# Transformer layer on eight cores: residual products one by one, Q and K stacks loaded per head, inverse sums in two float32r parts, first slices of x issued by ScalarE

## The chip, the cores and the metric

The kernel runs on the 8 cores of one Trainium2 chip, with no exchange between cores. The metric is device time in microseconds (us) of the slowest core, from the first to the last instruction plus what the launch adds. Each core has TensorE (PE in the rows; PEld is its weight load), VectorE (DVE), ScalarE (ACT), GpSimd (POOL) and the sync engine (SP), which here issues every DMA. All run their own instruction streams and meet in semaphores.

## What is computed

One post-norm transformer layer in float32: `x = layernorm(x + attention(x))`, then `x = layernorm(x + ffn(x))`, for x of 4 x 1024 x 512. Attention has 16 heads of 32 and a causal mask. The feed-forward part transforms its input and its hidden values (width 2048) by a Walsh-Hadamard transform and signs. Cut to what matters:

```python
scores = where(causal, einsum(q / sqrt(32), k), -1e10)
out = einsum(softmax(scores), v).reshape(b, s, 512)
x = layernorm(x + out @ w_out)
h = fwht(x * SU_ug) / 64
h = silu(h @ W_gate.T * s_gate) * (h @ W_up.T * s_up)
y = fwht(h * SU_dp) / 64 @ W_down.T * s_down
x = layernorm(x + y)
```

## The kernel before

Two cores share a batch element. Each takes 512 of the 1024 queries (every second one, four tiles of 128 rows) and computes all keys and values for itself. Products that need float32 are made of float32r operands: a value is rounded to a high part by one engine, a low part is made by a subtraction on another, and three matmuls (high x high, high x low, low x high, the `PASSES`) stand for one.

**Start.** DVE zeroes a tile, PE runs nine warming matmuls, and SP issues for each of four 128-row slices first x (L359, 256 KB), then the q weights (L362 in two halves for slice 0, L364 after that), and then four slices of the k weights (L366). ACT loads the table of Exp (L588) and rounds x (L593); DVE rounds the q weights (L741, L746) and makes the low part of x (L736); POOL makes the low part of the weights (L505, L510). `by_slices` (L971) multiplies slice by slice as they arrive. The first matmul needs the whole of slice 0 of x and the first half of slice 0 of the q weights. Four jobs of q, eight of k and eight of v follow (L1030, L1033).

**Attention.** Scores and weighted values go through 40 tiles g, five for each pair of heads. In a tile PE makes row products for the maxima (`row_item`, L1004), the transposed scores (L1057, mask added at L1061), and three tiles later the product with v (L1075). Q and K parts go through DRAM and come back stacked in 96 rows per head: `load_pair` (L377) loads a pair of heads by six DMAs, for pairs 4 to 7, once a stack is free. `load_max` (L403) puts the maxima beside them. These loads stand in SP's stream between the stores of outputs; the weights `wd_raw[3]` and `wo_raw` are issued ahead of the loop (L454, L456).

**The sums.** v has a column of ones, so row 33 of a head's output holds its sums. ACT copies a finished pair from PSUM in two copies of 33 rows (`pair_out`, L615), SP stores it by four DMAs (`store_o`, L417 sums, L419 outputs), DVE inverts the sums of two pairs (`inverse`, L775), SP loads them into four rows (L427), and PE spreads them over 128 rows by a float32 matmul with `select` (L995); that is one row item, `("inverse", kt)`. DVE multiplies the outputs with it (L782, L862 for the last), ACT rounds, DVE or POOL makes the low part. kt runs from 0 to 3, four heads each. Items 2 and 3 stand at the end of attention.

**Between attention and the feed-forward part.** PE runs `product(t, k)` (L1096, three matmuls) for k = 0 to 2 over the four row tiles t, with item ("inverse", 3) before the last tile of k = 2. Then, for each half of the tiles, two residual products per tile (L1116, identity times the high and low part of x) and `product(t, 3)`. DVE in the meantime runs: low part of kt = 2 (L819), `residual_low(0)` (L849), `inverse(3)`, `residual_low(1..3)`, `mix(0)` (L845, sum and difference of a 512 KB block of up and gate weights), the last normalising (L862) and its low part (L867), `mix(1)`, then the statistics of each row tile (L884). ACT runs `high_wug(0)` and `high_wug(1)` (L627) before the square roots. POOL runs the low parts of two rotations (L561) ahead of the low parts of two weight blocks (L555). After that come normalising, transposes (L1130), the transform (L1138), and the feed-forward loop of 16 blocks (24 matmuls at L1168, a rotation at L1155), then the down projection (L1193) and the second norm.

## Time and profile before

| | us |
|---|---|
| median of 3 runs | 333.58 |
| lowest, highest of 3 runs | 329.94, 374.09 |
| the profiled execution | 329.61 |
| span of its slowest core (5) | 326.9 |
| spans of its other cores | 322.3 to 326.5 |

| engine | busy us of the span | share |
|---|---|---|
| PE | 311.9 | 96% |
| PEld | 230.5 | 71% |
| DVE | 178.1 | 55% |
| POOL | 177.9 | 54% |
| ACT | 141.1 | 43% |

The execution lasts 2.7 us longer than the span of its slowest core. Busy shares are averages over very unlike stretches. A row of the timeline merges a run of like instructions, with their start, their length and their count; in brackets stands the idle time of the engine just before and what ended it.

### The profile page before, as it was taken

How to read it: one execution, taken by the hardware profiler on the slowest of the kernel's cores; microseconds unless marked ns; L12 is line 12 of the kernel's file. 1: busy time of each engine (PE TensorE's matmuls, PEld its weight loads, DVE VectorE, ACT ScalarE, POOL GpSimd, SP SyncE). 2: the span in 40 equal slices, each digit the busy share in tenths (PEclk: the TensorE clock that was granted, in tenths of full speed). 3: DMA queues.
4: the chain of work that ended last, by engine and by line, in shares of the span. 5: the costliest groups of instructions: out<-in, count | busy, mean ns of one | idle time of the engine just before them, and what ended most of it. 6: DMA issues, size and time to landing. Idle time of an engine off the chain costs nothing.

```text
span 326.5 us, 4326 instructions; the slowest of 8 cores (322.3 to 326.9 us)
## 1 busy us (share of the span) xinstructions
PE 311.9 (96%) x1581; PEld 230.5 (71%) x1581; DVE 178.1 (55%) x368; ACT 141.1 (43%) x209; POOL 177.9 (54%) x89
## 2 busy tenths in 40 slices
PE   4899999999999999999997999999999999999993
PEld 1688888876565555555665888888888888888882
DVE  0743616788666656662297777465564552322265
ACT  2235621215545545578648564545435444122210
POOL 4616299939999999991045075674665750000000
PEclk9699999999999999999999999999999999999998
DMA  5969999998735670132321042321311000000002
GB/s 66 294 168 210 397 216 222 263 276 295 199 87 113 133 157 18 26 123 83 97 66 65 23 164 73 112 83 64 128 67 64 0 2 0 0 2 1 1 32 96
DMA packets 14829, 36.63 MB, mean 112 GB/s; under 512 B 3844, under 2 KB 4696, under 8 KB 13784
## 3 DMA queue, kind: packets, MB, share of 16 engines
q1 hardware_dynamic: 14808, 36.36, 40.3%
q8 instruction: 12, 0.20, 0.2%
q14 instruction: 9, 0.07, 0.1%
HBM read 26.80 MB, written 5.24 MB: 98 GB/s over the span
## 4 chain that ended last, share of the span: by engine, by line
PE 86%; DVE 7%; DMA 3%; ACT 1%; SPq 1%; issue 1%; DVEq 0%
PE psum L1168 27%; PE psum L1075 11%; PE psum L1193 11%; PE psum L1004 8%; PE psum L971 7%; PE psum L1033 7%; PE psum L1057 6%; PE psum L1030 3%; DMA raw<-in_wqkv 2%; PE psum L1155 2%; PE psum L1061 1%; PE psum L1138 1%; DVE x_own_res_lo L849 1%; PE psum L995 1%; DVE stats L884 1%; DVE wug_mixed L845 1%
## 5 line engine op out<-in xcount | busy, mean ns | idle before, releaser
L1168 PE MATMUL psum<-xt,wug_part 128*128 128x512 f32 x384 | 90.1, 390 | 0.0
L1168 PEld LDWEIGHTS psum<-xt,wug_part 128*128 128x128 f32 x384 | 72.1, 188 | 15.6
L555 POOL TENSOR_TENSOR wug_part<-wug_mixed,wug_part 128x1024 fp32r<-128x1024 f32 x16 | 39.2, 2455 | 45.0 <-ACT wug_part L627 45.0
L634 ACT ACTIVATE probs<-psum 128x1024 f32<-128x1024 f32 (+1 forms) x40 | 37.6, 940 | 34.8 <-PE psum L1061 34.6
L797 DVE CUSTOM_DVE_ANT_0 masked_rows<-psum,row_mask 128x256 f32<-128x256 f32 (+1 forms) x64 | 34.2, 557 | 17.5 <-PE psum L1004 16.3
L1193 PE MATMUL psum<-wd_hi,h_part 128*128 128x512 f32 (+1 forms) x136 | 39.9, 376 | 0.0
L1075 PE MATMUL psum<-probs,v_all 128*33 128x512 f32 (+7 forms) x256 | 38.4, 413 | 0.0
L1004 PE MATMUL psum<-k_stacks,q_stacks 96*128 96x512 f32 (+1 forms) x96 | 36.9, 413 | 0.1
L845 DVE TENSOR_TENSOR wug_mixed<-wug_raw 128x512 f32<-128x512 f32 x32 | 30.6, 999 | 0.3 <-POOL wug_part L555 0.3
L910 DVE SCALAR_TENSOR_TENSOR hidden<-psum,ws_ug,silu 128x512 f32<-128x512 f32 x16 | 12.0, 752 | 34.3 <-PE psum L1168 32.8
L561 POOL TENSOR_TENSOR rot_part<-wd_raw,rot_part 128x512 fp32r<-128x512 f32 x16 | 21.1, 1320 | 15.2 <-ACT rot_part L656 15.2
L539 POOL TENSOR_TENSOR wd_raw<-spare 128x1024 f32<-128x1024 f32 x12 | 28.7, 2414 | 0.4
L539 POOL TENSOR_TENSOR spare<-wd_raw 128x1024 f32<-128x1024 f32 x12 | 28.2, 2372 | 0.5
L801 DVE TENSOR_REDUCE neg_max<-psum 128x1 f32<-128x512 f32 x32 | 22.0, 691 | 11.8 <-PE psum L1004 11.8
L1193 PEld LDWEIGHTS psum<-wd_hi,h_part 128*128 128x128 f32 x136 | 25.1, 188 | 4.7
L1004 PEld LDWEIGHTS psum<-k_stacks,q_stacks 96*128 96x128 f32 x96 | 17.2, 189 | 12.5 <-DVE neg_max L797 4.2
L902 DVE TENSOR_TENSOR h_part<-hidden,h_part 128x512 fp32r<-128x512 f32 x16 | 12.7, 793 | 24.4 <-ACT h_part L697 24.4
L1033 PE MATMUL psum<-wv_part,x_part 128*128 128x512 f32 x96 | 26.0, 394 | 0.0
L1057 PEld LDWEIGHTS psum<-q_stacks,k_stacks 97*128 97x128 f32 x128 | 22.2, 189 | 5.2 <-issue 3.3
L1057 PE MATMUL psum<-q_stacks,k_stacks 97*128 97x448 f32 (+7 forms) x128 | 25.8, 313 | 0.0
L1193 PE MATMUL psum<-wd_lo,h_part 128*128 128x512 f32 (+1 forms) x68 | 25.6, 377 | 0.0
L703 ACT ACTIVATE silu<-psum,ws_ug 128x512 f32<-128x512 f32 x16 | 11.1, 691 | 32.4 <-PE psum L1168 32.4
(112 smaller groups left out, 423.6 us busy)
## 6 DMA issues: line engine op xcount, KB each, us to landing
wug_raw<-in_wug SPq DMA_DIRECT2D x16, 512.0 KB, 3.4
wd_raw<-in_wd SPq DMA_DIRECT2D x4, 1024.0 KB, 10.9
q_stacks<-q_parts SPq DMA_DIRECT2D x24, 128.0 KB, 3.8
k_stacks<-stage_k SPq DMA_DIRECT2D x24, 128.0 KB, 3.8
k_stacks<-k_parts SPq DMA_DIRECT2D x12, 256.0 KB, 5.0
q_parts<-stage_q SPq DMA_DIRECT2D x4, 512.0 KB, 11.0
k_parts<-stage_k SPq DMA_DIRECT2D x2, 1024.0 KB, 8.4
raw<-in_wqkv SPq DMA_DIRECT2D x7, 256.0 KB, 7.5
```

The lines of the kernel that those rows point to most:

```text
L539: nc.gpsimd.tensor_tensor(dst[:, :, col], src[:, :, 0], src[:, :, 1], op).then_inc(bf_done, 1)
L555: nc.gpsimd.tensor_tensor(wug[f % 3][1], mixed_of(f), words(wug[f % 3][0]), ALU.subtract).then_inc(wug_done, 1)
L634: nc.scalar.activation(probs[g % NP][:, 0:n], bank(2 * (g % 2), n), ACT.Exp, scale=SCALE).then_inc(exp_done, 1)
L797: mm = nc.vector.tensor_tensor_reduce(masked_rows[r][:, col:col + w], b[:, col:col + w], row_mask[:, BANK - w:], -1.0, -MASKED, ALU.add, A ...
L845: nc.vector.tensor_tensor(dst[:, :, :, col], src[:, :, :, 0], src[:, :, :, 1], op).then_inc(mix_done, 1)
L971: mm = nc.tensor.matmul(bank(JOB_BANKS[job]), w_part[w][wp][:, k, m * P:(m + 1) * P], x_part[xp][:, k, :, 0, :], start=(k == 0 and n == 0) ...
L1004: mm = nc.tensor.matmul(out[:, col:col + w], q[:, t * P:(t + 1) * P], k[:, k0:k0 + w], start=x == 0, stop=x == len(products) - 1)
L1033: mm = nc.tensor.matmul(out, x_part[xp][:, k, m, :, :].rearrange("p o g -> p (o g)"), w_part[2][wp][:, k, :], start=x == 0, stop=x == 11)
L1057: nc.tensor.matmul(out[:, col:col + w], ks[s][:, h4, kb * P:(kb + 1) * P], qs[s][:, h4, G * kb:QN], start=col % BANK == 0, stop=False)
L1075: mm = nc.tensor.matmul(psum[rows, b + q0:b + QN], v_all[:, kb, 2 * pair + one, :], probs[g % NP][:, col:col + w], start=kb == 0, stop=kb ...
L1168: mm = nc.tensor.matmul(bank(banks[f % 2]), wug[f % 3][wp][:, which, k, :], xt[xp][:, k, :], start=n == 0 and x == 0, stop=n == KT - 1 and ...
L1193: mm = nc.tensor.matmul(out, h_part[hp][f % 4][:, t * P:(t + 1) * P], wd[wp][:, w, f, :], start=(f == (FT - 4 if half == 1 else 0) and n = ...
```

## The change

It has seven parts.

1. x at the start: the four slices of x are issued by ACT, ahead of its table load, and SP issues only the weights.
2. The inverse sums of kt = 2 and 3: DVE makes a rounded copy and a remainder (128 x 16) after the reciprocal, SP loads both into eight rows, and PE multiplies with a float32r `select` of eight rows. One more small cast of `select` stands on DVE early on.
3. The last pair: ACT copies the even head and DVE the odd one, SP stores both rows of sums first (semaphore `last_sums`), and the reciprocal waits for those alone; the normalising waits for the outputs.
4. Order on DVE: `mix(0)` runs before the last pair's copy, `inverse(3)` before all four `residual_low`, and `mix(1)` after the last `inverse_std`. On ACT `high_wug(1)` moves behind the copies of `xt`; on POOL `low_wug(0)` moves ahead of the two rotations.
5. PE: residual products of tiles 0 and 1 come first, then `product(t, 3)` with the residual products of tiles 2 and 3 each just before their own.
6. Stacks of pairs 4 to 7: `load_head` issues six DMAs per head, twelve per pair, and the row products wait per head.
7. `wd_raw[3]` and `wo_raw` are issued at g = 13 and g = 18, inside the loop.

```diff
                 for k in range(KT):
-                    sp.dma_start(raw[0][:, k, :], io["xt"][0, :, k, :]).then_inc(xo_ld[k], 16)
...
+                for k in range(KT):
+                    act.dma_start(raw[0][:, k, :], io["xt"][0, :, k, :]).then_inc(xo_ld[k], 16)
                 load_table(ACT.Exp)
...
+                def load_head(h, row):
+
+                    rows = slice(row * DH, (row + 1) * DH)
                     for stacks, dram, part in ((qs, q_dram, (0, 0, 1)[row]), (ks, k_dram, (0, 1, 0)[row])):
+                        sp.dma_start(words(stacks[h // 4 % 2][rows, h % 4, :]), dram[part, h * DH:(h + 1) * DH, :]
+                                     ).then_inc(head_ld[h % 2][h // 2 % PAIRS], 16)
...
+                    if pair == PAIRED - 1:
+                        sp.wait_ge(last_out, 1)
+                        for one in range(2):
+                            sp.dma_start(sum_cols[1][(row0 + one) * DH:(row0 + one + 1) * DH, :],
+                                         o_out[1][one * ODD_HEAD + DH:one * ODD_HEAD + VW, :]).then_inc(last_sums, 16)
...
+                    for part in range(2):
+                        sp.dma_start(words(sums_parts[kt % 2][part * KT:(part + 1) * KT, :]),
+                                     words(inverse_part[kt % 2][part][:, :])).then_inc(inverse_ld[kt % 2], 16)
...
-                sp.wait_ge(bf_done, BUTTERFLY)
-                sp.dma_start(wd_raw[3], io["wd"][3]).then_inc(wd_ld[3], 16)
-                sp.wait_ge(consts_done, 1)
-                sp.dma_start(wo_raw, io["wout"]).then_inc(wo_ld, 16)
...
+                        for one in range(2):
+                            for row in range(3):
+                                load_head(2 * (pair + PAIRS) + one, row)
+                    if g == 2 * PER_PAIR + 3:
+                        sp.wait_ge(bf_done, BUTTERFLY)
+                        sp.dma_start(wd_raw[3], io["wd"][3]).then_inc(wd_ld[3], 16)
+                    if g == 3 * PER_PAIR + 3:
+                        sp.wait_ge(consts_done, 1)
+                        sp.dma_start(wo_raw, io["wout"]).then_inc(wo_ld, 16)
...
+                low_wug(0)
                 for r in rots_at(0):
                     low_rot(r)
-                low_wug(0)
...
-                high_wug(1)
...
                     nc.scalar.copy(xt[0][:, k, :], bank(k)).then_inc(xt_hi, 1)
+                high_wug(1)
                 load_table(ACT.Silu)
...
+                    if kt >= 2:
+                        dve.wait_ge(inverse_done, 3 * (kt - 2) + 3)
+                        nc.vector.tensor_copy(inverse_part[kt % 2][0][:, :], sum_cols[kt % 2]).then_inc(inverse_done, 1)
+                        dve.wait_ge(inverse_done, 3 * (kt - 2) + 4)
+                        nc.vector.tensor_tensor(inverse_part[kt % 2][1][:, :], sum_cols[kt % 2],
+                                                words(inverse_part[kt % 2][0][:, :]),
+                                                ALU.subtract).then_inc(inverse_done, 1)
...
+                row_item(AT[("inverse", 2, 0)])
+                dve.wait_ge(pv_done, NT - LAG)
+                mix(0)
+                dve.wait_ge(pv_done, NT)
+                dve.wait_ge(o_st[1], 128)
+                odd = slice(ODD_HEAD, ODD_HEAD + VW)
+                nc.vector.tensor_copy(o_out[1][odd, :], psum[odd, OUT_BANKS[1] * BANK:OUT_BANKS[1] * BANK + QN]
+                                      ).then_inc(last_out, 1)
+                o_low(2)
...
-                residual_low(0)
                 inverse(3)
-                for t in range(1, TT):
+                for t in range(TT):
                     residual_low(t)
-                dve.wait_ge(pv_done, NT)
-                mix(0)
...
-                mix(1)
...
                 inverse_std(TT - 1)
+                mix(1)
...
+                residual(0)
+                residual(1)
+                for t in range(TT):
+                    if t >= 2:
+                        residual(t)
+                    if t % 2 == 0:
+                        pe.wait_ge(o_split, 2 + t // 2)
+                    product(t, KT - 1).then_inc(y_full, 1)
```

## Rows read from the trace of the kernel before

**Rows 1.** The page: chain by engine; one group (busy, mean ns, idle before).

```profile
PE 86%; DVE 7%; DMA 3%; ACT 1%; SPq 1%; issue 1%; DVEq 0%
...
L555 POOL TENSOR_TENSOR wug_part<-wug_mixed,wug_part 128x1024 fp32r<-128x1024 f32 x16 | 39.2, 2455 | 45.0 <-ACT wug_part L627 45.0
```

**Rows 2.** The chain in order of time, core 5: start us, us, what.

```profile
10.03 23.91 PE psum L971 x96
...
155.79 1.05 PE psum L995 x2
...
159.17 0.58 ACT o_out L615
...
164.45 3.36 DVE x_own_res_lo L849 x3
...
169.82 0.76 DVE o_part L867 x2
170.58 1.21 DVE wug_mixed L845 x2
171.79 0.62 DVE stats L884
...
182.70 5.47 PE psum L1168 x24
```

**Rows 3.** Timeline of core 5 around the end of attention and the products.

```profile
159.05 7.77 PE L1096 MATMUL psum<-wo,o_part 128*128 128x512 f32 x33
161.63 0.68 DVE L849 TENSOR_TENSOR x_own_res_lo<-x_own,x_own_res_hi 128x512 fp32r<-128x512 f32 x1
162.16 0.57 SPq L419 DMA_DIRECT2D o_half<-o_out  x1
163.67 2.99 POOL L561 TENSOR_TENSOR rot_part<-wd_raw,rot_part 128x512 fp32r<-128x512 f32 x2 [14.73 <-ACT rot_part L656]
164.28 0.25 DVE L775 RECIPROCAL sum_cols<-sum_cols 128x16 f32<-128x16 f32 x1 [1.97 <-DMA o_half<-o_out]
166.75 1.12 PE L995 MATMUL psum<-sums,select 4*128 4x512 f32 x2
170.02 1.04 ACT L627 CAST wug_part<-wug_mixed 128x1024 fp32r<-128x1024 f32 x1
170.30 1.67 PE L1096 MATMUL psum<-wo,o_part 128*128 128x512 f32 x6 [0.60 <-DVE o_part L867]
174.76 0.69 DVE L884 BATCH_NORM_STATS2 stats<-psum 128x6 f32<-128x512 f32 x1
```

**Rows 4.** Timeline of core 5 at the start: issues and first uses.

```profile
0.74 0.39 SPq L359 DMA_DIRECT2D raw<-in_xt  x1
1.19 0.88 SPq L362 DMA_DIRECT2D raw<-in_wqkv  x2
3.06 3.67 SPq L359 DMA_DIRECT2D raw<-in_xt  x1
8.34 0.62 ACT L593 CAST x_part<-raw 128x512 fp32r<-128x512 f32 x1 [6.11 <-DMA raw<-in_xt]
9.68 0.29 DVE L741 CAST wq_part<-raw 128x256 fp32r<-128x256 f32 x1 [8.54 <-DMA raw<-in_wqkv]
```

**Rows 5.** The chain in order of time of core 1, span 322.4 us.

```profile
6.65 21.64 PE psum L971 x94
```

**Rows 6.** DMA of core 5, 40 slices of 0 to 36 us: GB/s.

```profile
GB/s 0 0 20 91 57 73 56 84 42 71 312 257 184 285 312 205 178 234 364 355 221 75 20 36 109 273 382 228 294 332 339 309 283 256 205 370 411 382 403 405
```

**Rows 7.** Timeline of core 5, SP's queue in the attention loop.

```profile
84.16 0.42 SPq L382 DMA_DIRECT2D k_stacks<-k_parts  x1
118.53 0.70 SPq L403 DMA_DIRECT2D q_stacks<-neg_row  x1
151.34 0.63 SPq L427 DMA_DIRECT2D sums<-sum_cols  x1
```

**Rows 8.** Timeline of core 5, PE in the attention loop.

```profile
125.80 0.64 PE L1057 MATMUL psum<-q_stacks,k_stacks 97*128 97x512 f32 x2
```

## What the change does to the time

> **What bounds the kernel now.** I began with the spans of the cores and took core 5, the slowest. The page's chain puts 86% of the span on PE [rows 1], so a saving counts only where PE stands still or does work that is dropped. The chain in order of time [rows 2] shows two such places. One is the start: PE's first product starts at 10.03 us, and the 96 products of L971 take 23.91 us. On core 1 the same work, apart from two matmuls, takes 21.64 us and ends at 28.29 us [rows 5]; on core 5 it ends at 33.94. The other is 164.45 to 182.70 us, where the chain leaves PE for DVE: residual low parts, `mix(0)`, the last low part of the outputs, `mix(1)`, then the statistics. Between them and from 182.70 us on PE is the chain, in blocks of 24 matmuls in 5.47 us, and nothing in the change shortens those. So I timed the two places instruction by instruction [rows 3, 4] and looked at SP's queue for parts 6 and 7 [rows 7, 8].
>
> **Part 2, the select product.** In float32 it costs 1.05 us on the chain [rows 2], for kt = 2 and again for kt = 3. A float32r matmul of 512 columns costs PE 7.77/33 = 0.24 us in a run of 33 [rows 3]; only the contraction is shorter here, eight rows. So 1.05 - 0.24 = 0.81 us is saved each time if the sums are there. For kt = 2: the issue of the old load is at 151.34 us [rows 7]; two further 128 x 16 operations on DVE, bounded above by the reciprocal's 0.25 us [rows 3], put the first of two issues at 151.84 and the second at 152.5. From issue to use a small DMA took 2.1 us (162.16 to 164.28) [rows 3], so it lands at 154.6, and PE wants it at 155.79 [rows 2]. The margin is 1.2 us, and the 0.81 us is gained: the products with v behind it move forward. PE then starts `product` at 159.05 - 0.81 = 158.24 instead.
>
> **Part 3, the last sums.** With both copies beginning at about 158.4 us and 0.6 us each (ACT's took 0.58 [rows 2]; DVE's copy of 33 x 512 isn't in the trace, its nearest rows are its 128 x 512 operations from PSUM or SBUF at 0.68 to 0.69 [rows 3], so between 0.3 and 0.7), SP issues the two rows of sums at 159.05 and 159.6 us. They land at 161.7. Reciprocal and two small operations: 0.75 us at most, 162.45. Two issues of 0.63 us, the second at 163.1; use at 165.2. PE reaches item ("inverse", 3) at 166.75 - 0.81 = 165.94 us. Again it finds it ready, with 0.7 us to spare. Before, PE did not wait there either, so part 3 gives nothing by itself; it frees DVE of a late reciprocal.
>
> **Part 4, DVE.** This is the step that pays. Before, L849 took 3.36 us for three [rows 2], while POOL ran the two rotations at 163.67 [rows 3]; the one at 161.63, with POOL idle, took 0.68 us. In the new order POOL has `low_wug(0)` first, which can't start before ACT's `high_wug(0)` at about 167.6, so four residual low parts cost 4 x 0.68 = 2.7 us: 162.5 to 165.2. `mix(0)` is over by then: its block of weights is issued at about 153.1 us, usable near 157, and 1.2 us of mixing ends at 158.3, just as PV ends. So DVE waits for the select product: 165.94 + 0.24 + 0.2 of latency = 166.4 us. First half of the normalising, ACT's rounding, the low part, 0.4 each (the low parts took 0.76 for two halves [rows 2]): PE may go on with `product(0, 3)` at 167.6 us. PE itself is at 165.94 + 0.24 + three matmuls (0.71) + four residual ones (0.94) = 167.83. It no longer waits. Before it resumed at 170.30 [rows 3]: 2.47 us earlier.
>
> The Trainium skill (SBUF — State Buffer, on the shared port pair) says a DVE tensor_tensor with both inputs in SBUF and a GpSimd operation exclude each other for the whole instruction. The trace agrees, 1.12 us against 0.68; by that rule `mix(1)` in its new place could lose up to one POOL rotation, some 1.5 us, if they meet, and the sum would be 1.5 us less.
>
> **Parts 4 and 5, the statistics.** Before, `mix(1)` (170.58, 1.21 us) held the first statistics back to 171.79 [rows 2], and DVE then went tile by tile, 1.1 us each, to the fourth at 174.76 [rows 3]. Now PE sets the pace: from 167.83 come twelve product and four residual matmuls, 16 x 0.235 = 3.8 us, so the last tile is full at 171.7 us and its statistics start at 171.8. With the first at 168.7, the second at 169.4 and the third at 170.6 DVE keeps up. That is 174.76 - 171.8 = 2.96 us. From there the chain is as before: square root, scaling, transposes, transform. `mix(1)` runs from the end of the last scaling (174.1) to 175.35; the next DVE work, the low part of xs, was wanted at 178.36, so now at 175.4. It fits, barely. Unshown is a meeting with POOL's rotations: `low_wug(0)` 168.7 to 171.2, rotations to 174.2. Bounds 0 and 1.5 us (one rotation, half of 2.99 [rows 3]); I take 0, as POOL is nearly through. ACT's `high_wug(1)` (1.04 us [rows 3]) now starts when xt is rounded, about 1 us into the first block of 24 matmuls, and POOL's low part takes 2.46 us [rows 1]: ready 4.5 us into that block. PE wants it after the block and its rotation, 5.47 [rows 2] + 4 x 0.235 = 6.4 us. Cover 1.9 us, cost 0; if that cover goes, each us beyond is a us on PE.
>
> **Parts 6 and 7.** Twelve issues in place of six, 0.42 us each and 0.05 between them [rows 7], add about 2.8 us to SP's stream at g = 5, 10, 15, 20. `load_max` behind the last batch was issued at 118.53 us; it moves to about 121.3 plus 0.4 for `wo_raw`, 121.7, usable at 124.5. PE wants it at 125.80 [rows 8]. Cover 1.3 us, cost 0; if it goes, PE waits for the excess once per pair. The even head is complete after six issues as before, and the rows of the odd one come later. `wd_raw[3]` goes out at g = 13 and is wanted only by POOL's fourth butterfly, `wo_raw` at g = 18 and wanted at g = 31. A tile lasts 2.1 us, a 1 MB load well under 10: both are covered. Nor is anything gained, as the chain lies on PE through that stage.
>
> **Part 1, the start.** Before, x slice 0 arrives at 8.3 us and the weights' first half at 9.68 [rows 4]. SP issued it at 1.19 us, behind 0.39 us of x; now at 0.74. Upper bound of what issue alone gives: 0.45 us. But rates tell more: from 2.7 to 9 us core 5 moved only 42 to 91 GB/s, and then 184 to 312 [rows 6]. 384 KB must arrive before the first product either way. If a second queue moved more bytes in this time, core 5 could start like core 1, whose products end 5.65 us earlier (33.94 - 28.29) [rows 2, 5]. If the rate is what the memory gives, x takes turns with weights that were ahead of it, and the second half of slice 0's weights comes 256 KB later. At 70 GB/s that is 3.7 us, at 250 it is 1.0. PE has 1.4 us of work before it needs it. Bounds: 5.6 us gained, 2.3 us lost. I take 0.3 gained, near the issue row, as by 9.7 us the slow time is over.
>
> The Trainium skill (DMA: Bandwidth & Descriptors, "Issuing engines are not separate DMA queues") says that issuing from several engines saves only the sequencer's time. By it the start gives 0.45 us at most and the sum would be 326.2. No row before the change can show it.
>
> **Sum.** 2.96 + 0.3 = 3.3 us. From the profiled execution's 329.61 this makes 326.3. The lowest of the runs shown is 0.3 above that execution and the median 1.2%, which is more than this whole gain. I name 326.8 us.
>
> **Rivals.** *A, the second queue lifts the start* (0.15). For it: SP was held 3.67 us at its sixth issue [rows 4], so its queue was full. Against: the 16 DMA engines were shared anyway. With every core starting like core 1, whose span is 322.4 [rows 5], the time is 322.4 - 3.0 + 2.7 around the span = 322.1 us. *B, slower than before* (0.07): x and weights take turns, as the same page says under "Queues, rings and completion order". That half slice is late by 256 KB. At 42 GB/s, the lowest of the middle slices [rows 6], it is 6.1 us less 1.4 of cover, and PE, idle since its warming matmuls, also starts at its slow pace, 2 us (core 5's 23.91 against 21.64 and 0.47 for two matmuls more [rows 2, 5]). It decides from 4.4 us of delay (1.4 + 3.0), that is below 60 GB/s: about 331 to 333 us. *C, the gap stays* (0.18): the sums come later than PE, by landings of 3 rather than 2.1 us at each of the two hops, so that PE waits about 1.1 us at the select product, or `mix(1)` meets a rotation. The gain is 1.5: 328.0. *D, SP late* (0.05): the batches of twelve hold `load_max` back 1 us past its cover for three pairs, a loss of 3: about 329.5. *My forecast* (0.55), 325 to 328.
>
> **Chances.** The range 321.8 to 331.0 leaves out the far ends of A and B, and runs whose median stands 1% above the profiled execution as it did before. Its own range without rivals is 324.8 to 328.5. About 2% is what a measurement of this kernel can tell from no change, 6.6 us. Faster by more than that needs A nearly in full: 0.14. Slower needs B at its worst: 0.03. The rest, 0.83, is no difference.
>
> **What would show it.** Right: L995 of kt = 2 and 3 as one matmul of 0.24 us spacing; no wait of PE on L867; first statistics about 3 us earlier, counted from the end of L1033; three L849 in 2.1 us; the loop's first L1168 block 3 us earlier. Wrong: a wait of PE for `inverse_ld`, of L1004 or L1057 for a stack load, of f = 1 for its weights' low part, or the first L971 later than before. All differences after 34 us must be read against the end of L971, because start times differ by core by 4 us.

## The result, and the profile after: 335.62 us, 1.4% slower

The changed kernel took 335.62 us (median of 6, from 332.76) against 331.01 us (median of 6, from 329.94) for the kernel before in the same measurement. The ratio is 1.0139, with an interval of 1.0102 to 1.0177. The forecast was 326.8 us and a small gain, with a range up to 331.0 that the result lies outside. The loss stays within 2%, so the case is one of "no difference" by the bound used there, but its direction is certain and it is the wrong one. Some executions are slower as a whole, with the cores of one die or of both at a lower granted clock: ratios and stages below are read from undisturbed executions and cores, medians over all.

The profiled execution took 332.76 us; the spans of its cores run from 323.1 to 331.0 us. These are the lines of its page (core 0) that answer to [rows 1]: the clock and the rates by slice, the chain, and two groups; then two landings.

```profile
PEclk9999999995799999999999999999999999999999
...
PE 76%; DMA 13%; DVE 6%; SPq 2%; ACT 1%; issue 1%; POOL 0%; DVEq 0%; POOLq 0%
PE psum L1215 26%; PE psum L1240 11%; PE psum L1117 10%; PE psum L1046 7%; PE psum L1099 6%; DMA q_stacks<-neg_row 6%; PE psum L1075 5%; DMA ws_ug<-in_ws_ug 4%; DMA raw<-in_wqkv 3%; PE psum L1138 3%; PE psum L1202 2%; PE psum L1072 2%; PE psum L1103 1%; PE psum L1185 1%; DVE stats L919 1%
...
L1099 PE MATMUL psum<-q_stacks,k_stacks 97*128 97x448 f32 (+7 forms) x128 | 28.1, 335 | 3.5 <-DMA q_stacks<-neg_row 3.5
...
wd_raw<-in_wd SPq DMA_DIRECT2D x4, 1024.0 KB, 12.5
k_stacks<-k_parts SPq DMA_DIRECT2D x24, 128.0 KB, 4.4
```

Three things are new. DMA's part of the chain went from 3% to 13% (on core 0 here, core 5 there; loads of the start are 7 of the 13), and almost half of it is one small transfer, `load_max`: `q_stacks<-neg_row`, the row maxima that the second scores product (L1099, L1057 before) needs at the head of each pair. About half of that 6% is the one at pair 0, 9.67 us, which the chain of core 1 before has too (9.34); new are those of pairs 4 and 5. The clock row has a dip to 5 and 7 in two slices of the attention loop. And a 128 KB load takes 4.4 us to land (2.6 us in e1 below, where only part 7 is undone).

To place the loss I cut the run of PE into stages on each core: from the first matmul of the v projection (L1075, L1033 before) to the first `product` (L1138, L1096 before) is called attention here; from there to the first feed-forward matmul (L1215, L1168 before) is the stretch that parts 2 to 5 rework. Before, attention took 114.1 to 115.6 us on the eight cores (mean 114.7), and the stretch behind it 23.44 to 23.49. After:

| core | 0 | 1 | 2 | 3 | 4 | 5 | 6 | 7 |
|---|---|---|---|---|---|---|---|---|
| attention, us | 123.2 | 117.0 | 119.9 | 114.8 | 119.1 | 119.1 | 117.5 | 116.0 |
| product to feed-forward, us | 21.55 | 21.73 | 21.54 | 21.55 | 21.54 | 21.55 | 21.54 | 21.55 |

So the second stretch gained 1.9 us (1.7 on core 1), of 2.15 forecast for it (2.96 less the 0.81 of the select product of kt = 2, which lies in attention). Attention lost 3.7 us in the mean and 8.5 on the core that set the time. One place lost time on every core, the head of pair 4; on core 0 that was only 0.73 us, and most of its loss lies at pair 0, shown further down. This is PE's timeline of core 5 at the head of pair 4, before:

```profile
114.12 0.64 PE L1057 MATMUL psum<-q_stacks,k_stacks 97*128 97x512 f32 x2
...
115.09 1.06 PE L1075 MATMUL psum<-probs,v_all 128*33 128x384 f32 x8
```

And after:

```profile
111.58 0.50 PE L1046 MATMUL psum<-k_stacks,q_stacks 96*128 96x512 f32 x1
115.16 1.08 PE L1099 MATMUL psum<-q_stacks,k_stacks 97*128 97x512 f32 x2 [3.08 <-DMA q_stacks<-neg_row]
116.05 0.33 PE L1103 MATMUL psum<-diagonal_mask,eye_bf 128*128 128x64 bf16 x2
116.19 0.78 PE L1046 MATMUL psum<-k_stacks,q_stacks 96*128 96x256 f32 x2
116.89 1.92 PE L1117 MATMUL psum<-probs,v_all 128*33 128x384 f32 x8
118.75 0.50 PE L1046 MATMUL psum<-k_stacks,q_stacks 96*128 96x512 f32 x1
```

PE stands for 3.08 us, and then works slowly: the eight matmuls of L1117 take 1.92 us where the same eight take 1.06 before (L1075). The activity by stretch of the same core gives the clock (granted TensorE clock after the busy times, then DMA share and GB/s):

```profile
60.00:110.00 50.00, 49.33 (x316) 30.82 (x315) 34.28 (x104) 22.65 (x28) 43.21 (x17) 1.00 0.63 176
...
115.00:119.00 4.00, 3.84 (x15) 1.81 (x16) 0.78 (x4) 1.02 (x1) 3.99 (x2) 0.57 0.95 304
119.00:150.00 31.00, 30.58 (x209) 16.88 (x208) 18.23 (x48) 17.93 (x24) 26.46 (x12) 1.00 0.28 72
```

A mean of 0.57 in those 4 us is 0.5 for most of them, the 1.2 GHz level, after 50 us at 2.4 GHz. The wait was 3.1 us and the low clock cost about half of 3.4 us more. Waits at this place were 0.7 to 3.3 us on the eight cores, and five of them then ran at 0.5 for 3.4 or 6.8 us.

Why the maxima are late is in SP's queue. This is its timeline on core 5 after, and then the chain of waits over the same time:

```profile
102.07 0.71 SPq L488 DMA_DIRECT2D wd_raw<-in_wd  x1
102.82 0.42 SPq L385 DMA_DIRECT2D q_stacks<-q_parts  x1
...
108.17 0.42 SPq L385 DMA_DIRECT2D k_stacks<-k_parts  x1
108.63 0.68 SPq L405 DMA_DIRECT2D q_stacks<-neg_row  x1
```

```profile
108.17 0.42 SPq L385
108.63 6.48 DMA q_stacks<-neg_row
```

`wd_raw[3]`, 1 MB, is issued at 102.07; behind it stand the twelve loads of pair 6, and behind them the maxima of pair 4, issued at 108.63 and usable 6.5 us later. Before, the six loads began at 104.26 with no weights ahead, the maxima went out at 107.34, and PE took them at 114.12 without waiting:

```profile
107.34 0.68 SPq L403 DMA_DIRECT2D q_stacks<-neg_row  x1
```

Core 0, the slowest, lost most of its time elsewhere. This is its PE timeline at the head of pair 0, and its activity by stretch:

```profile
72.44 0.73 PE L1099 MATMUL psum<-q_stacks,k_stacks 97*128 97x512 f32 x2 [2.44 <-DMA q_stacks<-neg_row]
```

```profile
74.00:81.00 7.00, 7.00 (x34) 5.23 (x32) 4.58 (x15) 3.39 (x4) 5.00 (x2) 0.50 0.42 153
81.00:88.00 7.00, 7.00 (x27) 3.12 (x27) 2.34 (x8) 1.62 (x2) 6.92 (x4) 0.54 0.01 3
88.00:110.00 22.00, 22.00 (x156) 12.63 (x154) 14.34 (x44) 11.38 (x14) 21.69 (x9) 1.00 0.43 119
```

Here 2.44 us of waiting were followed by 13.6 us (73.8 to 87.4) at the low clock, some 6.8 us of lost work. Ahead of `load_max(0)` in SP's queue stand two 1 MB stores, `k_parts<-stage_k`, in both kernels: the second landed at 72.19 us here, and at 70.42 in the profiled core of before. No part of the change touches them. It is a hazard that both kernels carry, and it shows on a core now and then; it set the time of this one execution, so the profile alone doesn't tell what the change costs. The runs below do.

### The profile page after: what moved, and what is told of

Its sections match the earlier page's. It is cut to its first block, busy times and chain, and to the rows that moved or that the text cites. A ratio compares the mean times of both kernels' runs of the same rounds, so it can differ in the third digit from the quotient of the medians.

```text
span 331.0 us, 4361 instructions; the slowest of 8 cores (323.1 to 331.0 us)
## 1 busy us (share of the span) xinstructions
PE 315.5 (95%) x1579; PEld 232.1 (70%) x1579; DVE 178.5 (54%) x374; ACT 140.3 (42%) x208; POOL 175.7 (53%) x89
## 4 chain that ended last, share of the span: by engine, by line
PE 76%; DMA 13%; DVE 6%; SPq 2%; ACT 1%; issue 1%; POOL 0%; DVEq 0%; POOLq 0%
PE psum L1215 26%; PE psum L1240 11%; PE psum L1117 10%; PE psum L1046 7%; PE psum L1099 6%; DMA q_stacks<-neg_row 6%; PE psum L1075 5%; DMA ws_ug<-in_ws_ug 4%; DMA raw<-in_wqkv 3%; PE psum L1138 3%; PE psum L1202 2%; PE psum L1072 2%; PE psum L1103 1%; PE psum L1185 1%; DVE stats L919 1%
## 5 line engine op out<-in xcount | busy, mean ns | idle before, releaser
L1215 PE MATMUL psum<-xt,wug_part 128*128 128x512 f32 x384 | 90.1, 390 | 0.0
L1215 PEld LDWEIGHTS psum<-xt,wug_part 128*128 128x128 f32 x384 | 72.1, 188 | 15.6
L1117 PE MATMUL psum<-probs,v_all 128*33 128x512 f32 (+7 forms) x256 | 40.2, 428 | 0.0
L1046 PE MATMUL psum<-k_stacks,q_stacks 96*128 96x512 f32 (+1 forms) x96 | 38.4, 434 | 0.0
L874 DVE TENSOR_TENSOR wug_mixed<-wug_raw 128x512 f32<-128x512 f32 x32 | 32.9, 1070 | 0.3 <-POOL wug_part L571 0.3
L1099 PE MATMUL psum<-q_stacks,k_stacks 97*128 97x448 f32 (+7 forms) x128 | 28.1, 335 | 3.5 <-DMA q_stacks<-neg_row 3.5
L1099 PEld LDWEIGHTS psum<-q_stacks,k_stacks 97*128 97x128 f32 x128 | 23.8, 204 | 9.9 <-DMA q_stacks<-neg_row 4.5
L1046 PEld LDWEIGHTS psum<-k_stacks,q_stacks 96*128 96x128 f32 x96 | 18.2, 202 | 12.5 <-DVE neg_max L832 3.7
L1075 PE MATMUL psum<-wv_part,x_part 128*128 128x512 f32 x96 | 26.0, 394 | 0.0
L1117 PEld LDWEIGHTS psum<-probs,v_all 128*33 128x33 f32 x256 | 11.9, 112 | 18.5 <-issue 16.6
```

The costliest lines, as they stand in the source:

```text
L874: nc.vector.tensor_tensor(dst[:, :, :, col], src[:, :, :, 0], src[:, :, :, 1], op).then_inc(mix_done, 1)
L1046: mm = nc.tensor.matmul(out[:, col:col + w], q[:, t * P:(t + 1) * P], k[:, k0:k0 + w], start=x == 0, stop=x == len(products) - 1)
L1075: mm = nc.tensor.matmul(out, x_part[xp][:, k, m, :, :].rearrange("p o g -> p (o g)"), w_part[2][wp][:, k, :], start=x == 0, stop=x == 11)
L1099: nc.tensor.matmul(out[:, col:col + w], ks[s][:, h4, kb * P:(kb + 1) * P], qs[s][:, h4, G * kb:QN], start=col % BANK == 0, stop=False)
L1117: mm = nc.tensor.matmul(psum[rows, b + q0:b + QN], v_all[:, kb, 2 * pair + one, :], probs[g % NP][:, col:col + w], start=kb == 0, stop=kb ...
L1215: mm = nc.tensor.matmul(bank(banks[f % 2]), wug[f % 3][wp][:, which, k, :], xt[xp][:, k, :], start=n == 0 and x == 0, stop=n == KT - 1 and ...
```

## The experiments

The theory: the loss is part 7 (weights ahead of the maxima in SP's queue), and parts 2 to 5 gain what they should. The rivals: part 6's twelve issues hold the queue; part 1 delays the start; or DVE's new order costs somewhere. "Attention" and "product to feed-forward" below are the two stages of the table above.

| run | median, us | ratio to before, interval | attention, us | to feed-forward, us |
|---|---|---|---|---|
| after | 335.62 | 1.0139 [1.0102, 1.0177] | 114.8 to 123.2 | 21.54 to 21.73 |
| e1, part 7 undone | 331.41 | 0.9983 [0.9950, 1.0015] | 114.6 to 114.7 | 21.55, one 22.66 |
| e2, part 6 undone | 339.88 | 1.0146 [1.0043, 1.0250] | 115.0 to 119.9 | 21.54 to 21.70 |
| e3, 6 and 7 undone | 331.02 | 0.9970 [0.9937, 1.0004] | 113.5 to 114.8, one 120.3 | 21.54 to 21.69, one 23.90 |
| e4, 1, 6 and 7 undone | 329.05 | 0.9884 [0.9819, 0.9949] | 113.6 to 115.2 | 21.55 to 21.73, one 22.83 |
| g3, before + part 1 | 330.70 | 1.0043 [1.0015, 1.0071] | 114.3 to 115.4 | 23.45 |
| g2, x on SP, weights behind the maxima | 329.81 | 0.9986 [0.9946, 1.0025] | 113.5, two 114.5 | 21.55 to 24.14 |
| g1, the same, `mix(0)` moved | 333.85 | 0.9955 [0.9914, 0.9996] | 113.5, one 114.9 | 21.54 to 21.74 |
| k4, g1 again | 327.46 | 0.9868 [0.9804, 0.9932] | 113.5 to 115.4 | 21.54 to 21.69, one 22.15 |
| k2, k4 with the float32 select | 332.00 | 0.9898 [0.9836, 0.9961] | 114.1 to 115.6, one 119.7 | 22.2 |
| k3, k4 with x and weights in turns | 327.28 | 0.9870 [0.9802, 0.9938] | 113.5 to 114.7, one 118.9 | 21.54, one 22.83 |

f1 to f4, g4 and k1 have no ratio, and are told by the stages of the profiled execution; of f1 to f4 only cores 4 to 7 are read. Runs of one letter share a chip and a measurement of the kernel before; differences between letters are looser.

**e1: part 7 undone.**

```diff
                 staged_wait(sp, q_staged[2:] + k_staged[2:])
+                sp.wait_ge(bf_done, BUTTERFLY)
+                sp.dma_start(wd_raw[3], io["wd"][3]).then_inc(wd_ld[3], 16)
+                sp.wait_ge(consts_done, 1)
+                sp.dma_start(wo_raw, io["wout"]).then_inc(wo_ld, 16)
...
-                    if g == 2 * PER_PAIR + 3:
-                    if g == 3 * PER_PAIR + 3:
```

> The changed kernel with part 7 alone undone: wd_raw[3] and wo_raw are issued ahead of the loop again; twelve loads per pair stay. Theory W (the 1 MB load ahead of the stack loads holds the whole queue, and with it the maxima of pair 4): the wait of PE for q_stacks<-neg_row at the start of pair 4 (0.8 to 3.3 us in the changed kernel) is under 0.5 us on all cores, the low clock behind it is gone, and the time falls by 4 to 5 us, to about 328 to 331. Theory I (twelve issues on SP are what is late): the wait stays at 1 us or more and the time falls by under 1.5 us.

Attention fell to 114.6 to 114.7 us on all eight cores, with no wait at pair 4, and the ratio from 1.0139 to 0.9983, about 1.6%. Part 7 is the loss, and more than the whole of it. (The profiled execution of e1 was granted 0.95 of the clock through the loop, and its products with v took 1.1 us more in all than f3's; without that its attention would be about f3's 113.5.)

**e2: part 6 undone; e3: parts 6 and 7 undone; e4: parts 1, 6 and 7 undone.** e2 puts `load_pair` back, six issues of 256 KB, with the weights still in the loop; e3 has e1's edit as well; e4 also has x back on SP.

```diff
-                        for one in range(2):
-                            for row in range(3):
-                                load_head(2 * (pair + PAIRS) + one, row)
+                        for row in range(3):
+                            load_pair(pair + PAIRS, row)
```

> The changed kernel with part 6 alone undone: six loads per pair as before; wd_raw[3] still goes out at g = 13, just ahead of the stack loads of pair 6. Theory W: the same bytes stand in the queue behind the same 1 MB, so the maxima of pair 4 land at 114 us or later, PE waits 1 to 3 us there on most cores, and the time stays within 1.5 us of the changed kernel. Theory I: six issues fewer bring the maxima 2.8 us forward, the wait is gone, the time falls by 4 to 5 us.

> The changed kernel with parts 6 and 7 undone (SP's loop as before). Under either theory no wait at pair 4; parts 2 to 5 bring 2.7 us against the kernel before, and part 1 what it brings or costs. If part 1 is neutral: 328 us, ratio 0.992. If the two queues cost 1 to 2 us at the start (weights late), 329.5, ratio 0.996.

> The changed kernel with parts 1, 6 and 7 undone; parts 2 to 5 stay. From the end of L1033 to the first feed-forward product 2.7 us less than before on every core; the start as before. 328 us, ratio 0.992. If the start on two queues was a gain this is slower than the run with parts 6 and 7 alone undone, if it was a loss it is faster, by 1 to 2 us.

e2 was no better than the changed kernel: PE waited at pair 4 on every core, 1.20 to 4.48 us. With six issues the maxima went out 4.9 to 6.4 us before PE wanted them, in the changed kernel only 2.5 to 3.8 us, and PE waited as long. So it isn't the number of issues, it is the bytes of the megabyte ahead of them. e3 against e1 shows that part 6 makes no difference to the total that these runs resolve. In e4 PE waited 0.2 to 1.1 us near 90 us on seven cores for the first reloaded stack; its waits on one core:

```profile
PE psum L1041 <- DMA k_stacks<-k_parts: 0.8, 1, 0.8
```

In e1 and f3, with loads by head, this wait is absent: that is what part 6 can give, up to 1.1 us, and only where the weights stand before the loop: e2 and g4, by pairs with the weights in the loop, show 0.2 us there at most. From e3 to e4 the ratio falls by 0.9%, with intervals that overlap; that is the first sign against part 1.

**f1 and g3: part 1 alone on the kernel before.**

```diff
-                    sp.dma_start(raw[0][:, k, :], io["xt"][0, :, k, :]).then_inc(xo_ld[k], 16)
+                for k in range(KT):
+                    act.dma_start(raw[0][:, k, :], io["xt"][0, :, k, :]).then_inc(xo_ld[k], 16)
```

> The kernel before with part 1 alone: the four slices of x issued by ACT. Theory T (two queues take turns on the same 16 engines, so the weights of the slices come later and nothing comes earlier): slower by 1 to 3 us than before, ratio 1.003 to 1.009, the first k product no earlier on the mean of the cores. Theory Q (a second queue moves more in the first 9 us): faster by 1 us or more, ratio under 0.997.

> The kernel before with part 1 alone. Theory T (the queues take turns, the weights come later): 1 to 3 us slower, ratio 1.003 to 1.009, first k product later on the mean of the cores. Theory Q: 1 us or more faster, ratio under 0.997.

f1, on cores 4 to 7, has its first k product at 21.5 us in the mean, f2 to f4 at 20.1 (x on SP). g3 is slower by 0.43%, 1.4 us, with an interval clear of 1. The first product that uses the k weights began, in the mean over the cores, at 20.5 to 22.1 us in the six kernels with x on ACT's queue (mean 21.4) and at 18.9 to 21.4 in the twelve with x on SP's (mean 20.2). The two sets overlap, and in the changed kernel's own profile the loss doesn't show (20.53 against 20.46). So part 1 costs about 1.2 us in the mean over kernels, and the timed ratio agrees. On g3's own chip it is 21.8 us against 20.2 to 20.5 in g1, g2 and g4.

**f2 and g4: part 7 alone on the kernel before.** The edit is e1's, the other way round.

> The kernel before with part 7 alone: wd_raw[3] at g = 13 and wo_raw at g = 18. Theory W: it alone makes the stall, PE waits for q_stacks<-neg_row at the start of pair 4 for 1 us or more on most cores, and the kernel is 4 to 6 us slower, ratio 1.012 to 1.018. If the stall needs the twelve issues too, the wait is under 0.5 us and the ratio about 1.00.

> The kernel before with part 7 alone. In a run on a disturbed die every undisturbed core waited 1.1 to 4.1 us for the maxima of pair 4. Theory W: 4 to 6 us slower than before, ratio 1.012 to 1.018.

In f2 PE waited 1.13 to 4.06 us at pair 4 on cores 4 to 7, in g4 0.86 to 4.03 on all eight, and g4's attention took 115.5 to 122.5 us against 114.1 to 115.6 before. Its fastest execution took 336.44 us, the median of the kernel before beside it is 329.80, so the loss is rather above the 1.2 to 1.8% expected. The stall appears without any other part of the change. g4's waits of core 1:

```profile
PE psum L1059 <- DMA q_stacks<-neg_row: 4.0, 1, 4.0
```

**f3 and f4, g2: x on SP, and the weights early or behind the maxima.** f3 is e1 with x on SP. In f4 and g2 each weight is issued right behind that tile's `load_max`, not ahead of the next one:

```diff
-                    if g == 2 * PER_PAIR + 3:
+                    if g == 3 * PER_PAIR + 2:
...
-                    if g == 3 * PER_PAIR + 3:
+                    if g == 4 * PER_PAIR + 3:
```

> The changed kernel with parts 1 and 7 undone; loads by head, parts 2 to 5 stay. Against the run that has parts 1, 6 and 7 undone it tells what loads by head do: there PE waited 0.6 to 1.1 us near 90 us for the first reloaded stack on six cores. If the per-head wait helps, that wait is gone and it is 0.5 to 1 us faster: 328 us, ratio 0.987. If not, the same within 0.5 us.

> The changed kernel with part 1 undone and the two weight loads moved three and five tiles back, to g = 17 and g = 23, so that each is issued after the maxima of pairs 4 and 5 and not ahead of them. Theory W: no wait of 0.5 us or more at pair 4 nor at pair 5, no low clock there, ratio 0.985 to 0.99 against before. If a 1 MB load anywhere in the loop delays the maxima of the next pair, a wait of 1 us or more appears one pair later and the ratio is over 0.995.

> Part 1 undone, weight loads behind the maxima of pairs 4 and 5, mix(0) where the change puts it. No wait at pairs 4 and 5. Theory M: one or two cores wait over 1 us for the sums of kt = 3, which costs 3 us there, so it is 0.5 to 2 us slower than with mix(0) behind the copy: ratio 0.988 to 0.995.

f4's and g2's weights go out at g = 17 and 23, four and five tiles later than in the change. In f3 attention took 113.5 us on three of four cores, and 117.3 on one that waited 1.17 us at pair 0; with the weights early there is no wait at pair 4. In f4 it took 113.5 us on all four cores, in g2 on six of eight. With the weights where they no longer stand ahead of anything PE waits for, no wait at pair 4 was left. This is the DMA view, KB of one transfer and us from issue to landing, for the loads of pair 6: first the changed kernel (core 2, 102 to 111 us), then the version with the weights behind (k4, core 5, 105 to 113 us).

```profile
wd_raw<-in_wd SPq DMA_DIRECT2D x1, 1024.0 KB, 8.1
k_stacks<-k_parts SPq DMA_DIRECT2D x6, 128.0 KB, 5.9
```

```profile
wd_raw<-in_wd SPq DMA_DIRECT2D x1, 1024.0 KB, 5.9
k_stacks<-k_parts SPq DMA_DIRECT2D x6, 128.0 KB, 2.5
```

Six equal loads, 5.9 us behind the megabyte and 2.5 us ahead of it. SP's row of the maxima and PE's timeline of the latter core at the head of pair 4, with no wait:

```profile
110.80 0.68 SPq L406 DMA_DIRECT2D q_stacks<-neg_row  x1
```

```profile
114.59 0.50 PE L1044 MATMUL psum<-k_stacks,q_stacks 96*128 96x512 f32 x1
114.93 0.64 PE L1097 MATMUL psum<-q_stacks,k_stacks 97*128 97x512 f32 x2
...
115.89 1.06 PE L1115 MATMUL psum<-probs,v_all 128*33 128x384 f32 x8
```

But g2 was no faster than before in all, 0.9986, where 0.988 to 0.995 was expected. One of f4's four cores and four of g2's eight needed 22.2 to 24.7 us from product to feed-forward. This is core 5 of f4 there, DVE and PE:

```profile
157.04 1.29 DVE L873 TENSOR_TENSOR wug_mixed<-wug_raw 128x512 f32<-128x512 f32 x2 [1.82 <-DMA wug_raw<-in_wug]
158.37 0.69 DVE L881 COPY o_out<-psum 33x512 f32<-33x512 f32 x1
...
161.53 0.25 DVE L798 RECIPROCAL sum_cols<-sum_cols 128x16 f32<-128x16 f32 x1 [1.74 <-DMA sum_cols<-o_out]
...
166.05 0.47 PE L1034 MATMUL psum<-sums_parts,select_f32r 8*128 8x512 f32 x1 [1.55 <-DMA sums_parts<-inverse_part]
```

DVE waited at `mix(0)` for the block of weights, and the copy of the odd head's sums stands behind it in program order. ACT had copied the even head at 156.83; DVE's copy came at 158.37. The reciprocal, the two loads of sums and PE were late in turn by 1.55 us, and PE's next matmuls ran at the low clock: L1155 in 0.63 us instead of 0.39. The same shows on every other core that waited 0.5 us or more at this select product with `mix(0)` in this place (e1, e3 and e4 one core each, g2 four): the odd copy began 1.2 to 2.0 us after the first `product`, on the other cores 0.1 to 0.6. Slow landings add to it: on g2's core 1, which waited 2.51 us, the last parts of the sums took 4.2 us from issue to use, on its core 2 only 2.1.

**g1 and k4: `mix(0)` behind the copy and the low part.** Against g2:

```diff
-                dve.wait_ge(pv_done, NT - LAG)
-                mix(0)
...
                 o_low(2)
+                mix(0)
```

> Part 1 undone, the two weight loads behind the maxima of pairs 4 and 5 (g = 17 and 23), and mix(0) on DVE moved from ahead of the odd head's copy to behind the low part of kt = 2, ahead of the last reciprocal. Theory M (in the run without this move DVE sat at mix(0) until its block of weights landed, copied the odd head 1.5 us late, and the last sums came late: PE waited 1.55 us at the select product of kt = 3 on core 5 and 1.25 on core 1, and its matmuls behind it ran at a slow pace): no core waits there over 0.3 us, every core goes from the first product to the feed-forward loop in 21.5 to 21.8 us. Time 326 to 328 where before is 330 to 332: ratio 0.985 to 0.990. If the late sums have another cause (landing times), one or two cores of eight still wait 1 us or more.

> The best kernel again: part 1 undone, weight loads at g = 17 and 23, mix(0) behind the copy. No wait of PE at pairs 4 and 5 or at the select product of kt = 3; ratio 0.988 to 0.993.

In g1 the stretch took 21.54 to 21.74 us on eight cores of eight, with no wait of over 0.15 us at the select product; in k4 on seven of eight, with one wait of 0.57. The odd copy began 0.12 us after the first `product` on every core of g1, k1, k2, k3 and k4. g1's ratio was 0.9955, less of a gain than the 0.985 to 0.990 expected, and k4's, on another chip, 0.9868; both intervals lie below 1 and overlap only from 0.9914 to 0.9932, so the two estimates of the gain are 0.5 and 1.3%, and it isn't settled more closely. Nor do g1's and g2's intervals part: that moving `mix(0)` pays is shown by the stretch and the copy, not by the total. The wait at the select product has become rarer, not impossible: beside k4's one core, k3 shows one of 1.21 us and k1 two of 0.96 and 0.99, against four cores of eight in g2. No version measured better: e4 and k3 are the same within their intervals. In k4 core 7 waited 1.23 us at pair 0 (115.4). Core 3 of k4 lost 1.3 us in attention (114.8), and k1's core 4 7.9 (121.4), at a new place: PE waits for the sums of kt = 0. SP's timeline and PE's on core 3 of k4:

```profile
110.18 0.55 SPq L489 DMA_DIRECT2D wd_raw<-in_wd  x1
110.77 0.65 SPq L437 DMA_DIRECT2D sums<-sum_cols  x1
```

```profile
119.13 1.09 PE L1030 MATMUL psum<-sums,select 4*128 4x512 f32 x2 [1.31 <-DMA sums<-sum_cols]
```

The moved megabyte now stands 0.6 us ahead of the next small transfer that PE wants. It landed at 118.68 us on this core, and PE went on at 119.13; on core 5 it landed at 117.43 and there was no wait. So g1's order is right for the maxima and marginal for the sums; the weights behind `load_inverse(0)` as well would be the next version, and wasn't tried.

**k1: rotations first on POOL. k2: the old float32 select. k3: turns on one queue.** Each is one edit on k4's kernel. k1 puts `low_wug(0)` back behind `low_rot`; k2 drops the two parts and takes `sums` and the four rows of `select` again; k3 issues x slice k+1 ahead of weight slice k, all on SP, so that x and weights alternate as they do with two queues.

```diff
-                low_wug(0)
                 for r in rots_at(0):
                     low_rot(r)
+                low_wug(0)
```

```diff
-                            pe.wait_ge(inverse_ld[h % 2], 48)
-                            mm = nc.tensor.matmul(out, select_r[:, :], sums_parts[h % 2], start=True, stop=True)
+                        pe.wait_ge(inverse_ld[h % 2], 16 * (h // 2 + 1))
+                        mm = nc.tensor.matmul(out, select[0:KT, :], sums[h % 2], start=True, stop=True)
```

```diff
+                for k in range(2):
+                    load_x(k)
+                    sp.dma_start(raw[1][:, 0, HALVES[k]], io["wqkv"][0, :, 0, HALVES[k]]).then_inc((wq_ld[0], wq_half_ld)[k], 16)
```

> The best kernel so far (part 1 undone, weight loads behind the maxima, mix(0) behind the copy) with the order on POOL undone: the two rotations run before low_wug(0). Forecast's theory (DVE's residual low parts take 1.12 us beside POOL's rotations and 0.68 us alone, and POOL's order is what frees them): the four residual low parts take 4.0 us or more in place of 2.5, the last normalising starts up to 1.5 us later, PE waits 0.5 to 1.5 us for the last low part, and the way from the first product to the feed-forward loop is 22.0 to 23.0 us in place of 21.55. Rival (the new place of inverse(3) alone was enough): no change, 21.5 to 21.7.

> The best kernel with part 2 undone: float32 select, one load of sums, no rounding of them. If the float32r select product saves what PE shows (1.05 down to 0.43 us, twice), the end of attention is 0.6 us later, and the way from the first product to the feed-forward loop 22.1 to 22.2 us in place of 21.55: 1.2 us in all. If the earlier arrival of the sums (one load, two operations fewer, about 1.1 us) matters more, it loses less than 1.2.

> The best kernel with the start's loads all on SP, in the order x0, first half of w0, x1, second half of w0, x2, w1, x3, w2, w3, as two queues in turn would deliver them. If the order is the cause of the late start: the first k product comes 1 us or more later on the mean of the cores than with x0, w0, w0, x1, w1 (20.1 us over eight profiles), 21 us or later. If two queues at once are the cause: 20.0 to 20.5 us.

k1: 21.76 to 21.84 us, 0.22 more than 21.55, and on two cores 22.58, where PE waited for the sums. That is less than the 22.0 to 23.0 expected, though the collision is there; DVE and POOL on core 0 of k1, and then the same DVE group of g1, where POOL is idle:

```profile
159.37 3.50 POOL L578 TENSOR_TENSOR rot_part<-wd_raw,rot_part 128x512 fp32r<-128x512 f32 x2 [13.67 <-ACT rot_part L675]
159.34 4.68 DVE L885 TENSOR_TENSOR x_own_res_lo<-x_own,x_own_res_hi 128x512 fp32r<-128x512 f32 x4
```

```profile
162.84 2.49 DVE L885 TENSOR_TENSOR x_own_res_lo<-x_own,x_own_res_hi 128x512 fp32r<-128x512 f32 x4
```

Four low parts cost 4.68 us beside the rotations and 2.49 alone, 2.2 us of DVE time, but only 0.22 us of PE's: the rest falls in time when DVE would have waited for the sums. The Trainium skill (SBUF — State Buffer, on the shared port pair) has DVE and GpSimd exclude each other for such instructions; the trace agrees in direction, with 1.17 us for one low part in the mean of four against 0.62.

k2: 22.2 us, and attention 114.1 on the cores without a wait instead of 113.5, that is 0.64 and 0.6 us, 1.2 in all, for two select products; the ratios of k2 and k4 don't part. k3: the k product began at 20.05 us, no later than with x first (20.2 in the mean), which speaks against the order of whole transfers as what makes part 1 slow. It is one profile, though, and the ratios of k3 and k4 are known to 0.7% only, where 0.43% is in question; how two queues mix within a transfer k3 doesn't reproduce.

## Why the forecast was wrong

**The step that failed is that of parts 6 and 7.** It said that `wd_raw[3]` at g = 13 "is wanted only by POOL's fourth butterfly", that a 1 MB load takes well under 10 us, and that both were covered. That asks when the load itself is wanted, and not who stands behind it in the queue. Behind it were twelve loads and the maxima of pair 4. On core 5 PE reached the maxima at 112.1 (111.58 and 0.5), 3.5 us after their issue at 108.63, where before it had 6.8 us (107.34 to 114.12) and where k4 shows 4.1 us to be enough without a megabyte ahead (110.80 to 114.93). The cover of `load_max` was worked out for pair 5 alone (1.3 us, from [rows 7, 8]) and only in issue time. The same sum for pair 4, 107.34 + 2.8 + 0.7 for the weight's issue + 2.8 to use, gives 113.6 against 114.12, so even that cover was thin; the 3.4 us that the bytes of a megabyte added to the landings behind them weren't in it. Nor were they at pair 5, where `wo_raw` (issued at 112.92) stands ahead of twelve loads and of the maxima (120.39) in the same way and was counted as 0.4 us. There it turned out well: PE wanted these maxima 4.3 to 9.0 us after their issue, and only core 0 waited, 0.37 us. e1, f2 and g4 show this alone to be the loss: 1.6% of the time, 5.2 us.

**A second term was missing altogether: the clock.** The forecast priced a wait at its own length. Here waits of 3.08 and 2.44 us were followed by 3.4 and 13.6 us at the 1.2 GHz level, and half of that time is lost too. The start's slow pace in [rows 2, 5] showed what PE does after standing still; I used it for rival B and nowhere else. Rival D had the place, `load_max` held back, but by the count of issues, at 1 us for three pairs, with a chance of 0.05 and 329.5 us. By mechanism it was the nearest; e2 shows that its own cause, twelve issues for six, isn't what did it.

**Part 1** was taken as 0.3 us of gain and measured 1.4 us of loss (g3). The profile had the first product of q 0.6 us earlier (mean of the cores 7.19 against 7.80 us), but that was luck: over all kernels it began at 7.9 us with x on ACT and at 7.4 with x on SP, so no run supports the gain from issue time either. By the first k product the difference has grown to 1.2 us. SP, which issues only the weights there, was held for 1.3 us or more from 2.1 us on, at its fourth issue, on 27 of 48 cores; with x on SP no core was held so long before 3.0 us. Whether that makes the loss isn't shown. Rival B had the sign, at about a fifth of its price (6.1 - 1.4 + 2 = 6.7 us), though k3 speaks against its mechanism, the order: with x and weights in turns on one queue no loss shows. Why two queues cost time is open.

**Part 2** was right in direction, 0.62 us each instead of 0.81. The chain and the timeline of core 5 after:

```profile
158.46 0.42 PE psum L1035
...
161.16 7.72 PE psum L1138 x33
168.88 0.43 PE psum L1035
...
174.96 0.62 DVE stats L919
```

```profile
161.09 7.79 PE L1138 MATMUL psum<-wo,o_part 128*128 128x512 f32 x33
168.81 0.50 PE L1035 MATMUL psum<-sums_parts,select_f32r 8*128 8x512 f32 x1
169.24 0.96 PE L1138 MATMUL psum<-wo,o_part 128*128 128x512 f32 x3
170.03 0.39 PE L1156 MATMUL psum<-x_own_res_hi,eye_f32r 128*128 128x512 f32 x1
```

A single float32r product after a change of operands advances the chain by 0.43 us, not by the 0.24 of one in a run of 33.

**Parts 3 to 5** were right where nothing disturbed them: PE goes from the last product to the select product to `product(0, 3)` with no wait, and the fourth statistics begin 13.80 us after the first `product` (161.16 to 174.96), forecast 13.56, before 15.71. With the select product of kt = 2 the gain is 1.91 + 0.62 = 2.53 us against 2.96 forecast, and the difference of 0.4 is twice the mis-sized select. The collision of `mix(1)` with a rotation, held at 0 with a bound of 1.5 us, did not come: the rotations ended at 176.44, `mix(1)` began at 177.07.

**`mix(0)` done "just as PV ends"** was the weak step among these. It rested on an issue at about 153.1 us, usable near 157. In the profile after it held; in f4 and g2 it did not on five cores of twelve, and cost 0.5 to 2.5 us of waiting, on f4's core the low clock as well; e1, e3 and e4 have one such core each (22.66, 23.90, 22.83 us). The forecast gave this no chance. Rival C, the sums late by slow landings, had the wait and a part of its cause: with `mix(0)` out of the way, last parts that took 4.0 and 4.2 us from issue to use still made waits of 0.99 us (k1) and 1.21 us (k3).

**The sum**, then: 2.5 us gained in the middle, 1.4 lost at the start, 5.2 lost at pair 4, 4.1 us slower by these terms, which come from different runs; measured 4.6.

## What to carry to other kernels

Before moving a large load, read the queue behind it, not only its own deadline: list what is issued after it up to the next transfer that the bounding engine waits for, and add the time of the bytes ahead to the landing of each. Put such a load right behind the urgent small transfer, not ahead of it, and look for the next urgent one behind it, as k4's core 3 shows. Price each wait of PE of a microsecond or more with the slow clock behind it, and keep work that waits for a DMA out of the program order ahead of a copy that someone else's chain depends on.

## What the runs showed of the hardware

- One megabyte ahead in the same queue raised the landing of six 128 KB loads from 2.5 to 5.9 us, though each was issued at the same 0.46 us pace. The Trainium skill (DMA: Bandwidth & Descriptors, under "Two DMAs through the same engine are not ordered") has the descriptors of one queue on one DMA engine start in order; the trace agrees with that.
- The price of a wait varied. In the changed kernel 3.08 us brought 3.4 us at the low level on core 5, 2.44 us brought 13.6 us on core 0, and 1.03 us on core 3 brought none. Waits of nearly one length brought 3.4 us (1.64, core 1 of the changed kernel), 10.2 us (1.67, e3's core 5) and 13.7 us (1.69, k1's core 4), and 2.51 us at the select product of g2's core 1 brought none.
- The same four transfers of x on a second queue made the kernel 0.43% slower. The Trainium skill (DMA: Bandwidth & Descriptors, under "Issuing engines are not separate DMA queues") has issuing from several engines save issue time and no more; the runs agree that nothing more is gained. The cause of the loss is open.
- Nothing above settles why the second `k_parts` store lands between 67.1 and 72.2 us from core to core of the changed kernel. The wait at pair 0 goes with it: on core 0 of the changed kernel PE went on 0.25 us behind its landing (72.44, 72.19), on k4's core 7 0.23 us (69.60, 69.37).
